# A static timetable of stages gets inner marks, and an offset for each engine and stage

### What is the reference?

```python
h = _layernorm(x, axis=-1) * (1 + ca) + sa
x = x + ga * _L0_attn_ref(h, ...)     # stages A (features, state) and B (output)
h = _layernorm(x, axis=-1) * (1 + cb) + sb
x = x + gb * _L0_ffn_ref(h, ...)      # stages C (norm, router) and D (experts)
...
# _L1_attn_ref: stages E (norm, projections), F (top-k), G (selected rows)
q_norm = jnp.sum(jnp.abs(q), axis=-1)
u = min(int(FACTOR * math.log(T)), T)
_, index = jax.lax.top_k(q_norm, u)
scores = jnp.einsum('bhqd,bhkd->bhqk', q, k) * scale
scores = jnp.where(causal, scores, -jnp.inf)
sel_scores = jnp.take_along_axis(scores, index[..., None], axis=2)
sel_attn = jax.nn.softmax(sel_scores, axis=-1)
sel_out = jnp.einsum('bhut,bhtd->bhud', sel_attn, v)
attn_output = attn_output.at[bI, hI, index].set(sel_out)
...
# _L1_ffn_ref: stages H (norm, router) and I (experts)
top_idx = jnp.argmax(expert_probs, axis=-1)
for e in range(NUM_EXPERTS):
    mask = onehot[..., e:e + 1]
    expert_out = jnp.einsum('bsh,hd->bsd', hidden_states * mask, expert_W[e]) + expert_b[e]
    routed = routed + expert_out * mask
```

### What was edited?

TIMES gets two to five marks for each stage, evenly spaced in the stage's place, with time linear between two marks. BEHIND shifts a stage on ScalarE or VectorE against TensorE's table. `follow` no longer starts a stage on an engine while that engine has a predecessor of it (BEFORE) open. Each engine keeps the same instructions; their order changes. The delays in `late` are summed as before.

```diff
--- before.py
+++ after.py
@@ -55,11 +55,25 @@
 
 
 
-TIMES = {("A", 0): (9.87, 52.65), ("B", 0): (50.47, 63.83), ("C", 0): (73.62, 88.22), ("D", 0): (85.36, 142.9),
-         ("A", 1): (53.7, 109.9), ("B", 1): (121.61, 139.54), ("C", 1): (151.03, 160.86), ("D", 1): (157.57, 228.87),
-         ("E", 0): (150.79, 168.21), ("F", 0): (175.71, 183.34), ("G", 0): (194.96, 246.66), ("H", 0): (194.4, 237.24),
-         ("I", 0): (193.47, 230.52), ("E", 1): (148.21, 150.4), ("F", 1): (221.15, 253.25), ("G", 1): (183.39, 221.93),
-         ("H", 1): (213.81, 232.21), ("I", 1): (178.47, 185.49)}
+TIMES = {("A", 0): (9.87, 20.56, 31.26, 41.95, 52.65), ("B", 0): (50.92, 57.6, 64.28),
+         ("C", 0): (71.73, 79.46, 87.84), ("D", 0): (86.52, 100.91, 115.29, 128.51, 142.9),
+         ("A", 1): (52.74, 66.79, 80.84, 94.89, 108.94), ("B", 1): (121.53, 128.19, 139.88),
+         ("C", 1): (151.84, 155.8, 160.07), ("D", 1): (148.6, 166.19, 182.94, 201.49, 219.08),
+         ("E", 0): (148.88, 158.86, 163.51), ("F", 0): (171.88, 191.14),
+         ("G", 0): (200.58, 206.56, 219.48, 231.88, 245.51), ("H", 0): (222.45, 244.16, 265.58),
+         ("I", 0): (186.5, 203.65, 229.76), ("E", 1): (150.09, 152.07, 152.65),
+         ("F", 1): (218.83, 250.99), ("G", 1): (167.94, 177.22, 186.96, 195.77, 205.04),
+         ("H", 1): (208.79, 217.68, 236.67), ("I", 1): (208.36, 211.87, 215.38)}
+
+
+BEHIND = {("ACT", "A", 0): -0.2, ("DVE", "A", 0): 2.11, ("ACT", "B", 0): -0.78, ("DVE", "B", 0): 0.0, ("ACT", "C", 0): 0.0,
+          ("DVE", "C", 0): -0.17, ("ACT", "D", 0): 0.0, ("DVE", "D", 0): 0.0, ("ACT", "A", 1): -0.46, ("DVE", "A", 1): 0.0,
+          ("ACT", "B", 1): -0.31, ("DVE", "B", 1): 0.0, ("ACT", "C", 1): -0.15, ("DVE", "C", 1): 0.0, ("ACT", "D", 1): 0.0,
+          ("DVE", "D", 1): 0.09, ("ACT", "E", 0): 0.69, ("DVE", "E", 0): 0.0, ("ACT", "F", 0): 0.0, ("DVE", "F", 0): 0.16,
+          ("ACT", "G", 0): 0.0, ("DVE", "G", 0): 0.13, ("ACT", "H", 0): 0.0, ("DVE", "H", 0): 0.04, ("ACT", "I", 0): 0.0,
+          ("DVE", "I", 0): 0.0, ("ACT", "E", 1): 0.0, ("DVE", "E", 1): -1.18, ("ACT", "F", 1): 1.65, ("DVE", "F", 1): 0.67,
+          ("ACT", "G", 1): 0.0, ("DVE", "G", 1): 0.25, ("ACT", "H", 1): -1.58, ("DVE", "H", 1): -0.94, ("ACT", "I", 1): -0.36,
+          ("DVE", "I", 1): 0.0}
 
 
 
@@ -84,19 +98,27 @@
         self.done_by = {}
 
     def clock(self, key, at):
-        start, end = TIMES[key]
-        return start + at * (end - start) + sum(delay for place, delay in self.late[key] if place <= at)
-
-    def follow(self, stages):
-        agenda = [[self.clock(key, 0.0), n, stages[key[0]](key[1]), key]
+        marks = TIMES[key]
+        place = at * (len(marks) - 1)
+        n = min(int(place), len(marks) - 2)
+        return marks[n] + (place - n) * (marks[n + 1] - marks[n]) + sum(delay for start, delay in self.late[key] if start <= at)
+
+    def follow(self, engine, stages):
+        agenda = [[self.clock(key, 0.0) + BEHIND.get((engine, *key), 0.0), n, stages[key[0]](key[1]), key]
                   for n, key in enumerate(TIMES) if key[0] in stages]
+        waiting = {key: list(before) for key, before in BEFORE.items()}
         while agenda:
             entry = min(agenda, key=lambda a: a[:2])
+            open_stages = [e for e in agenda if e[3] in waiting.get(entry[3], ())]
+            if open_stages:
+                entry[0] = min(e[0] for e in open_stages) + 0.01
+                continue
+            waiting.pop(entry[3], None)
             at = next(entry[2], None)
             if at is None:
                 agenda.remove(entry)
             else:
-                entry[0] = self.clock(entry[3], at)
+                entry[0] = self.clock(entry[3], at) + BEHIND.get((engine, *entry[3]), 0.0)
 
     def lead(self, stages, next_banks):
         agenda = [[self.clock(key, 0.0), n, stages[key[0]](key[1]), key, 0.0, "", ()] for n, key in enumerate(TIMES)]
@@ -1005,7 +1027,7 @@
                 turned_weights(1, b)
 
             setup()
-            plan.follow(dict(A=stage_a, B=stage_b, C=stage_c, D=stage_d, E=stage_e, G=stage_g, H=stage_h))
+            plan.follow("ACT", dict(A=stage_a, B=stage_b, C=stage_c, D=stage_d, E=stage_e, G=stage_g, H=stage_h))
 
 
         @block.gpsimd
@@ -1082,7 +1104,7 @@
                         pool.wait_ge(folded1, FOLD1[0] + 2 * (bb + 1))
 
             setup()
-            plan.follow(dict(F=stage_f))
+            plan.follow("POOL", dict(F=stage_f))
 
 
         @block.vector
@@ -1458,7 +1480,7 @@
                 residual(("ffn", b, 1), b, 1)
 
             setup()
-            plan.follow(dict(A=stage_a, B=stage_b, C=stage_c, D=stage_d, E=stage_e, F=stage_f, G=stage_g, H=stage_h,
+            plan.follow("DVE", dict(A=stage_a, B=stage_b, C=stage_c, D=stage_d, E=stage_e, F=stage_f, G=stage_g, H=stage_h,
                            I=stage_i))
 
 
```

### Where does the old version spend its time?

One profiled execution on the slowest core, in us unless ns is written; L12 is line 12 of the kernel. 1 busy time (PEld: TensorE's weight loads), 2 busy tenths in 40 slices (PEclk: granted clock), 3 DMA queues, 4 the chain that ended last, 5 costly groups with the idle time before them and its releaser, 6 DMA issues.

```text
span 414.1 us, 6353 instructions
## 1 busy us (share of the span) xinstructions
PE 340.2 (82%) x2337; PEld 237.8 (57%) x2337; DVE 282.0 (68%) x777; ACT 196.0 (47%) x352; POOL 22.3 (5%) x42
## 2 busy tenths in 40 slices
PE   5678788677999999669963999996927789997896
PEld 5556525556566457455532655675624547985786
DVE  3767543676667355944999678679799777555655
ACT  3558734386865334544511339996214265224100
POOL 7000000000000000008200000002000000000000
PEclk9969969898999999858986899999976599998999
DMA  8720000000233110003110210000000000000001
GB/s 244 160 56 2 2 0 2 0 2 2 76 132 116 40 50 0 1 2 147 59 51 2 101 52 1 0 2 0 2 0 0 2 0 2 0 2 25 27 0 52
DMA packets 15733, 14.64 MB, mean 35 GB/s; under 512 B 4756, under 2 KB 13400, under 8 KB 15704
## 3 DMA queue, kind: packets, MB, share of 16 engines
q1 hardware_dynamic: 14840, 13.20, 10.2%
q10 hardware_dynamic: 864, 1.05, 0.8%
HBM read 13.13 MB, written 1.11 MB: 34 GB/s over the span
## 4 chain that ended last, share of the span: by engine, by line
PE 50%; DVE 25%; ACT 15%; issue 6%; DMA 3%; SPq 0%; DVEq 0%; ACTq 0%
PE psum L568 9%; PE psum L386 8%; PE psum L745 7%; PE psum L578 4%; DVE seli L1349 3%; DVE sel L1346 3%; DVE qnT L1352 2%; PE psum L490 2%; DVE feat L1199 2%; DVE feat L1201 2%; PE psum L670 2%; PE psum L493 2%; ACT srow L959 2%; PE psum L645 2%; PE psum L656 2%
## 5 line engine op out<-in xcount | busy, mean ns | idle before, releaser
L568 PE MATMUL psum<-hT,gup 128*128 128x512 f32 x128 | 64.4, 627 | 0.0
L578 PEld LDWEIGHTS psum<-downg,act_sb 128*128 128x128 f32 x256 | 34.6, 200 | 27.5 <-DVE act_sb L1312 17.0
L917 ACT ACTIVATE t_sb<-psum,gub 128x512 f32<-128x512 f32 x32 | 22.0, 687 | 54.6 <-PE psum L568 33.1
L578 PE MATMUL psum<-downg,act_sb 128*128 128x128 f32 x256 | 35.8, 286 | 11.9 <-DVE act_sb L1312 11.9
L568 PEld LDWEIGHTS psum<-hT,gup 128*128 128x128 f32 x128 | 23.5, 203 | 20.1 <-issue 20.0
L745 PE MATMUL psum<-ewg,hm 128*128 128x128 f32 x256 | 33.4, 285 | 0.8 <-DVE hm L1449 0.7
L745 PEld LDWEIGHTS psum<-ewg,hm 128*128 128x128 f32 x256 | 31.4, 196 | 4.2 <-issue 2.2
L386 PE MATMUL psum<-ident,xn 128*128 128x128 f32 x64 | 13.4, 363 | 21.0 <-issue 10.4
L1449 DVE SCALAR_TENSOR_TENSOR hm<-psum,hT 128x512 f32<-128x512 f32 x32 | 21.7, 688 | 12.7 <-PE psum L745 11.0
L844 ACT ACTIVATE featT<-psum 128x512 f32<-128x512 f32 (+1 forms) x48 | 23.7, 526 | 12.9 <-PE psum L386 12.5
L386 PE MATMUL psum<-ident,feat 128*128 128x128 f32 x160 | 27.3, 310 | 1.8 <-ACT featT L844 1.8
(11 more groups left out here) (195 smaller groups left out, 626.6 us busy)
## 6 DMA issues: line engine op xcount, KB each, us to landing
wb<-w_rows SPq DMA_DIRECT2D x16, 512.0 KB, 3.8
x_sb<-in_L_attn_x_dram SPq DMA_DIRECT2D x4, 256.0 KB, 6.2
gup<-_L_ffn_gate_up_proj_dram SPq DMA_DIRECT2D x1, 1024.0 KB, 6.4
out_dram<-x_sb SPq DMA_DIRECT2D x4, 256.0 KB, 2.3
featT<-in_L_wmod_dram ACTq DMA_DIRECT2D x2, 384.0 KB, 3.5
downg<-in_L_ffn_down_proj_dram SPq DMA_DIRECT2D x1, 512.0 KB
ewg<-in_L_ffn_expert_W_dram SPq DMA_DIRECT2D x1, 512.0 KB
wqkv<-in_L_attn_w_kv_dram ACTq DMA_DIRECT2D x1, 128.0 KB, 5.0
```

The lines of the kernel that those rows point to most:

```text
L568: filled(mm(ps, gup[:, e, c:c + I], hT[:, bcols(b, k)], start=True, stop=True), key)
L578: last = mm(sums[k][:, t * P:(t + 1) * P], act_sb[:, i % 2, t * P:(t + 1) * P], downg[:, b, e, :], start=False, stop=(e == E - 1), skip_gr ...
L917: freed(fn(t_sb[:, i % 2, :], ready(act, key), ACT.Gelu_apprx_sigmoid, bias=gub[:, 0, e:e + 1]), key)
```

### How long did it take before?

| what | value |
|---|---|
| time, median of 3 runs | 415.94 us (415.69 to 416.31) |
| profiled execution, its own time | 416.14 us |
| span of the profile | 414.1 us |
| mean granted TensorE clock | 0.909 |
| TensorE matmul busy | 340.2 us (82%) |
| TensorE weight load busy | 237.8 us (57%) |
| VectorE busy | 282.0 us (68%) |
| ScalarE busy | 196.0 us (47%) |
| GpSimd busy | 22.3 us (5%) |
| chain that ended last | TensorE 50%, VectorE 25%, ScalarE 15%, issue 6%, DMA 3% |

### Did it help?

The edit saved 1.2% of the run time.

The kernel after took 411.40 us (median of 12 runs, 409.14 to 414.39) and the kernel before 416.61 us (415.69 to 418.42) beside it. The ratio is 0.9882, with a 95% interval from 0.9848 to 0.9916: 1.2% faster.

A forecast was written before the change was run, and what follows sets the result against it. The prediction took TensorE, working 340 of 414 us, to set most of the chain, idle where VectorE's serial top-k runs. Its terms summed as 415.9 - 2.4 - 2 = 411.5 us, range 403 to 419.5 us.

The forecast's parts named there:

- Only idle time and clock can change: Whole kernel: no instruction is added or removed, so any difference must come from idle time and clock.
- No step of D is in the chain from the first MAX8: Top-k of sample 0: after the first MAX8 at 204.78 us, the chain has D back only at 231.17 us.
- Three more products lie between the top-k passes: Stage F of sample 0: F ends 5.4 us later, TensorE gains three D steps, 7.8 us; net 2.4 us less.
- The strongest way to slower: Stage G of sample 0: delayed by the full 5.4 us, half regained at the end; 418.5 us, slower given 0.30.
- Stretching stage I over H: End: I of sample 0 lasts through more of H of sample 1, taking 2 us of a 2.81 us gap.
- The leads and lags and the early stages are zero together: ScalarE's and VectorE's small shifts and the early stages: taken together as zero.
- Stage F of sample 1 gains nothing: Top-k of sample 1: F keeps its length beside nothing TensorE could do, so no gain.

### Why the time was right and the reason wrong

**The main cause.** The change made the kernel 1.2% faster (411.40 against 416.61 us, ratio 0.9882, 0.9848 to 0.9916) through two exchanges that the prediction did not see; an exchange swaps neighbouring steps of two stages in one engine's in-order instruction stream. With these two alone, on the old order, the kernel took 411.06 us, ratio 0.9894 (0.9869 to 0.9918). With everything else of the change and not these two it took 416.47 us, ratio 1.0002 (0.9974 to 1.0030).

**The larger of the two** is on VectorE, where stage C of sample 1 (router) meets stage E of sample 0 (normalisation). Before, the addition of the router's bias came first and sat waiting 3.30 us for TensorE's logits, and the normalisation's reciprocal stood behind it with its input ready. Exchanged, the normalisation fills part of that wait, of which 1.47 us are left; from C's first transposes to those of its weights TensorE needed 11.2 us and not 14.2 us, at granted clocks of 0.51 and 0.50. Alone it gave 412.96 us, ratio 0.9928 (0.9902 to 0.9955). The Trainium skill, in "TensorE: Matmul & The Clock Gate", section "Architectural detail: the array is 16× 32×32, not 1× 128×128", states that ScalarE and VectorE take their queues in strict order; the trace agrees, the reciprocal started right behind the 3.30 us wait.

**The smaller** is on TensorE: the first transposes of A of sample 1 go ahead of the third product of B of sample 0. With the old order ScalarE waited 2.01 us for them, with the copy of that product behind them in its stream. Alone it gave 413.71 us, ratio 0.9955 (0.9920 to 0.9989). The traces bear out 1.0 us of it as order (B in 20.1 to 20.2 us in three traces with the new order against 21.1 to 21.3 us in three with the old, all at a granted clock of 0.76 from 53 to 60 us); whether the exchange also changes which clock is granted, single profiles cannot tell.

Now the prediction's steps:

- *Only idle time and clock can change.* Right: TensorE was busy 340.2 us before and 340.1 us after, VectorE 282.0 us both times.
- *No step of D is in the chain from the first MAX8, at 204.78 us, to 231.17 us.* Misread: the chain of the kernel before has steps of D from 224.55 us on, its matmuls L578 and L568, and TensorE worked on D from 212.87 us to about 217 us too.
- *Three more products lie between the top-k passes; this costs the passes 5.4 us and saves three steps of D, 7.8 us, net 2.4 us.* The count was right, five products and not two, and the first MAX8 stood 27.0 us ahead of the first step after the passes (`idxexp`) in the kernel after and not 21.3 us, 5.7 us more. The saving was sized too large: only two products fewer were left behind, 9 and not 11, as the third came from ahead of the first MAX8. With only these exchanges the trace showed a net 1.8 us from the transposes of the weights in C of sample 1 to D's last matmul. In the time none of it is shown: that kernel ran between 411.7 and 418.8 us in two groups, and all exchanges but the two, these among them, gave 1.0002.
- *The strongest way to slower: the 5.4 us are paid in full and the three steps of D would have hidden anyway.* This did not happen: in all three traces with these exchanges the same stretch was shorter than the 91.8 us before, 90.7, 90.0 and 89.9 us.
- *Stretching stage I over H gives 2 us at the end, out of the 2.81 us gap.* The mechanism was wrong: the gap stood unchanged, 2.80 or 2.81 us, in the traces of all eight kernels. TensorE's next step behind it is the transposes of H's normalised rows, which VectorE wrote from 374.42 us on, in a gap that ran from 372.82 to 375.63 us; that the gap is a wait for them is read from the trace and was not tried. All exchanges from E of sample 1 on, alone, gave a ratio of 0.9970 (0.9945 to 0.9995), 1.2 us by the ratio and between 0.2 and 2.3 us by the interval. This term and the one before it, 4.4 us, are too large together: all exchanges but the two gave 1.1 us at most by the interval.
- *The leads and lags and the early stages are zero together.* This is the step that failed. A shift in the table is small in time, but where it carries one step past another that waits, the work behind can start earlier by up to the whole wait. The one on VectorE was worth 3.0 us by its ratio (0.0072 of 416.1 us), the one on TensorE 1.9 us.
- *Stage F of sample 1 gains nothing.* Not refuted: from 300 to 335 us TensorE worked 22.3 us before and 21.3 us after.

So the 411.5 us came out by luck, by compensation: two terms of 2.4 and 2 us that the timed runs do not bear out stood for two of 3.0 and 1.9 us that were left out.

**What stays open.** In the kernel with only the exchanges around the top-k, and in the one with all but the two, the traces show 1.8 and 1.9 us saved from the transposes of the weights in C of sample 1 to D's last matmul; the time of the latter shows no gain. Its profiled execution was already 0.9 us late at the end of A of sample 0, where no exchange lies yet. It lost more between B of sample 0 and C of sample 1, and that is not its order: it took 99.5 us there at a granted clock of 0.93, and the kernel after, with the same order in this stretch, 98.1 us at 0.96. Behind D's last matmul the new order took 130.9, 132.1 and 132.9 us in three traces and the old order 129.8 to 131.4 us in five, so single profiles cannot tell whether the saving is lost there to the new order or to the clock.

### What carries over to other kernels?

When only the order of in-order streams changes, look first for pairs in which an instruction that waits stands ahead of one that is ready: the wait in front of the first is the most that an exchange can return, and the chain behind the second tells whether it counts. Filling a long visible hole, as the top-k here, may return little. If a change is a bundle of many small exchanges, write the order out as a list and time both a few exchanges alone and everything but them.

### What did the runs show of the hardware?

The granted clock of the same instructions in the same order differed from one execution to the next: from 53 to 60 us it was 0.52, 0.76 or 1.00 of full speed in kernels that all had the order of before up to there, 1.00 being 2.4 GHz, and stage B took 22.3 us at 0.52 and 19.5 us at 1.00. From the end of B of sample 0 to C of sample 1 there are two groups, whatever the order: 98.1 to 98.3 us at a granted clock of 0.96 in five traces, 98.8 to 99.5 us at 0.93 in three. The kernel before, unchanged, ran from 412.97 to 419.26 us over the three comparisons, 1.5%, wider than the effect of the change. The profiles of before and after alone would have given the exchange of A's transposes with B's product 2.1 us, twice what equal clocks show. In "TensorE: Matmul & The Clock Gate", section "What's actually happening", the Trainium skill says of a kernel's start that how many matmuls run at the lower clock varies between runs of one kernel; the windows above show such a variation in the middle of a kernel, 0.52, 0.76 and 1.00.

An operation on VectorE can also be six times its usual length while GpSimd works beside it. In the kernel before, `u_sb` (L1302) has a median of 421 ns; this one, with GpSimd at work from 195.58 to 198.26 us, took 2.57 us:

```profile
195.97 2.57 DVE L1302 TENSOR_SCALAR u_sb<-u_sb 128x512 f32<-128x512 f32 x1
```

```profile
195.58 2.68 POOL L1059 TENSOR_TENSOR ewg<-ewg,gate 128x1024 f32<-128x1024 f32 x1
```

In seven of the eight traces this `u_sb` took 2.56 to 2.58 us. In that of the kernel with only the exchange of the normalisation, where the operation of GpSimd began 0.09 us ahead of the step before `u_sb`, that step (`t_sb`, usually 0.69 us) took 2.81 us and `u_sb` 1.49 us, so which step is slow goes with GpSimd. An addition that reads PSUM kept its 0.69 us beside such an operation (`qv`, at 191.52 us in the kernel before). The slow operations are in the traces of before and of after alike and so are no part of the difference; why they are slow was not tried.
